# Constant matmuls between the opening scores of three attentions and ahead of the expert router's transposes

## The edit

In the first seven pairs of each `attend`, two constant products follow each `first`, so 28 in each attention; the bank is O, which the first `mix` clears before it is used. In the expert block 18 constant products into bank 5 stand after the ninth spread of the scan's state and before the wait for the ranked weights. The arguments `lead` and `beside` are added, and no call gives them.

```diff
+            SPARE = {"l0": 4, "l1": 4, "f2": 4}
+
-            def attend(names, tail=None):
+            def attend(names, tail=None, lead=None):
...
                     if at >= LAG:
                         lap(names, at - LAG, front)
                     else:
                         front(0)
+                        idle(SPARE[name], 2)
                         front(1)
+                        if lead:
+                            lead(at)
+                        idle(SPARE[name], 2)
...
                 up(0)
                 spread_state(8)
+                idle(5, 18)
                 router_weights("m2", E2, 7)
                 up(1)
...
-            def attend(names):
+            def attend(names, beside=None):
...
                             m += 1
+                            if beside:
+                                beside(m)
```

## What the kernel has to compute

```
# l0: plain attention; l1 adds a bias by distance; f0 and f2 are causal
scores = einsum('bhqd,bhkd->bhqk', q, k) * scale      # + bias / causal mask
attn   = softmax(scores, axis=-1)
out    = einsum('bhqk,bhkd->bhqd', attn, v)
...
# third layer's expert block, after its attention f2
logits = h2 @ Wr + br
top1   = argmax(logits, axis=-1)
u      = einsum('td,edf->tef', xt, W1) + b1           # 8 experts
act    = u1 * sigmoid(u2)
y      = take_along_axis(einsum('teh,ehd->ted', act, W2) + b2, top1, 1)
```

## Baseline

| what | value |
|---|---|
| time, median of three | 9180.76 us |
| the profiled execution | 9179.03 us, span 9177.2 us |
| busy share of the span | PE 77%, DVE 62%, ACT 45%, POOL 22% |
| mean granted TensorE clock | 0.881 of full speed |
| first scores of l0 (L530), 64 calls' first matmuls between 3505.9 and 3547.0 us | 372 to 631 ns, median 602 ns |
| constant products (L484), whole span | x1440, 388.2 us busy, 382 ns mean |
| maxima (L1061), whole span | x2048, 1992.9 us busy |

### Profiler output for the unedited kernel

The page is one execution under the profiler, slowest core; times in us unless marked ns, Lnnn a source line. Parts: engine busy times, 40 slices in busy tenths (PEclk is TensorE's granted clock), DMA queues, the critical chain, the costliest instruction groups (busy, mean ns, idle before and its releaser), DMA issues. The chain is left out here.

```text
span 9177.2 us, 127284 instructions
## 1 busy us (share of the span) xinstructions
PE 7095.5 (77%) x50616; PEld 3234.5 (35%) x50808; DVE 5677.5 (62%) x7323; ACT 4137.9 (45%) x7813; POOL 2005.1 (22%) x2180
## 2 busy tenths in 40 slices
PE   6778777787777877778777777877777777787777
PEld 2333333333333433333333333333333333333333
DVE  5575665746657476574755747557475574755757
ACT  3435444354443444444444444444444544445444
POOL 1131221312113131131311313113131121312203
PEclk8889888898888988889898888888889889888889
DMA  1000000000000000000010000100001000000000
GB/s 61 19 25 15 17 19 19 26 14 17 19 28 18 13 17 21 26 18 16 13 29 18 18 19 10 29 18 18 19 10 29 18 18 19 17 23 17 19 18 19
DMA packets 168542, 185.08 MB, mean 20 GB/s; under 512 B 29534, under 2 KB 164990, under 8 KB 165342
## 3 DMA queue, kind: packets, MB, share of 16 engines
q1 hardware_dynamic: 167902, 176.30, 6.4%
HBM read 47.49 MB, written 4.19 MB: 6 GB/s over the span
## 5 line engine op out<-in xcount | busy, mean ns | idle before, releaser
L1630 ACT ACTIVATE B<-psum 128x512 f32<-128x512 f32 (+3 forms) x4096 | 1877.2, 519 | 1716.2 <-PE psum L573 661.5
L1061 DVE TENSOR_REDUCE neg_maxes<-psum 128x2 f32<-128x1024 f32 (+3 forms) x2048 | 1992.9, 1021 | 744.0 <-PE psum L536 391.5
L472 PE MATMUL psum<-B,wall 128*128 128x512 f32 (+3 forms) x4264 | 1644.6, 533 | 821.0 <-POOL B L2032 311.4
L472 PEld LDWEIGHTS psum<-B,wall 128*128 128x128 f32 (+1 forms) x4264 | 780.3, 231 | 1473.5 <-issue 544.2
L598 PE MATMUL psum<-B,V 128*18 128x512 f32 (+3 forms) x8192 | 964.2, 544 | 16.9 <-ACT B L1630 16.9
L1992 POOL TENSOR_TENSOR B<-B 128x512 f32<-128x512 f32 x512 | 645.1, 1268 | 990.2 <-DVE B L1393 990.2
L1942 POOL CAST peak_parts<-peakT 16x128 bf16<-16x128 f32 x256 | 71.5, 279 | 3078.4 <-DVE peakT L1072 3078.4
L571 PE MATMUL psum<-Q,K 64*128 64x512 bf16 (+3 forms) x2048 | 528.3, 321 | 71.4 <-ACT B L1630 41.2
L472 PE MATMUL psum<-B,Q 128*128 128x512 f32 x1024 | 556.9, 671 | 33.5 <-DVE wT L1439 33.5
L533 PE MATMUL psum<-K,Q 64*128 64x128 bf16 (+3 forms) x2048 | 430.2, 342 | 180.8 <-DVE neg_maxes L1061 98.3
L1051 DVE TENSOR_TENSOR B<-B 128x512 f32<-128x512 f32 x128 | 88.2, 689 | 626.9 <-ACT B L1643 626.9
(11 more groups left out here) (345 smaller groups left out, 12525.3 us busy)
## 6 DMA issues: line engine op xcount, KB each, us to landing
K<-kp SPq DMA_DIRECT2D x390, 128.0 KB, 2.6
Q<-qp SPq DMA_DIRECT2D x294, 128.0 KB, 2.6
Q<-in_w SPq DMA_DIRECT2D x16, 2048.0 KB, 7.3
Q<-B SPq DMA_DIRECT2D x96, 128.0 KB, 2.4
Q<-peak_parts SPq DMA_DIRECT2D x768, 4.0 KB
K<-B SPq DMA_DIRECT2D x48, 128.0 KB, 2.5
K<-pair SPq DMA_DIRECT2D x48, 128.0 KB, 2.4
N<-in_x SPq DMA_DIRECT2D x17, 256.0 KB, 3.6
```

The costliest lines, as they stand in the source:

```text
L472: return te.matmul(dst, lhsT, rhs, start=first, stop=last)
L1061: v.tensor_reduce(neg_maxes[:, :].rearrange("p (g f x) -> p g f x", g=GROUPS, f=2)[:, g, :, k], ring(n)[:, :, 0:w], AX.X, ALU.max, negate= ...
L1630: fn(prob[:, u % 2, j, lo:T], second_bank(m)[:, lo:T], ACT.Exp).then_inc(exped, 1)
```

## A guess before measuring

VectorE's maxima were to pace the openings, TensorE the laps once second scores join; the terms, 7.8 us a batch or 125 us over 16, were discounted to about 90 us off, giving 9090 us, between 9030 and 9150.

## Measured

The kernel needs nearly the same time, 0.3% less.

The changed kernel takes 9146.82 us, the median of five runs (9135.04 to 9150.13), against 9180.76 us (9161.47 to 9187.27). The ratio is 0.997, with a 95% interval of 0.9956 to 0.9984: about 34 us less, 2.1 us a batch, where 90 us were forecast. The profiled execution took 9146.82 us.

What follows compares the result with a forecast made beforehand.

Steps and rivals of the forecast that it cites:

- TensorE is slow in the openings and the constants bring the clock up: Openings: TensorE idles about half the time at clock 0.50; two constants beside a first score keep it 70 to 80% busy.
- The router, 1 us off: Router: 18 products put copied weights 2.6 us later; warm second products and next 3.5 us of steps leave 1 us off.
- l0, 2.5 us off: l0's opening, per batch: VectorE's 3.27 us wait at the laps goes, less up to 0.9 us for constants at 0.50.
- the cold start: l0's opening: the first two or three pairs, at clock 0.50, pay up to 0.9 us for two constants.
- l1, 2.3 us off: l1's opening, per batch: it enters warm, and its first 5 us of laps at 0.50 halve, 2.3 us off.
- f2 (causal attention), 2 us off: f2's opening, per batch: first peaks about 1.5 us later, 3.5 us won from 8.6 us of laps at 0.50.
- The sum and its discount: Whole kernel: 7.8 us a batch, times 16 is 125 us, cut to about 90 us as some gains meet another wait.
- The forecast of slower: Clock stays 0.50 in l0 and f2; l0 loses 4.8 us, f2 10, router 2.6; about 9420 us; slower by over 0.3%: 0.06.

## Looking back

### Why the prediction was right in direction and wrong in size

**The main cause.** (l0, l1 and f2 are the attentions whose first seven pairs got the constants; a peak is the maxima of one group, turned and copied.) The changed kernel gained 34 us and not about 90, first of all because the 18 constants at the router stand in front of the transposes on the path to the end. They put the copied weights 2.86 us later, and the warm clock gives only 2.51 us of it back in the expert steps. With 6 in place of 18 and nothing else changed, the kernel took 9071.37 us against 9174.32 of the kernel before, ratio 0.9883 (0.9859 to 0.9907), where the one with 18 had 0.997 (0.9956 to 0.9984); VectorE's wait for the transposes fell from 43.5 us to 3.5 us over the span, and the stretches from f2's last peak through the expert steps took together 2.48 us less than before and not 1.07 us more. That is 3.55 us a batch, 57 us of the some 80 us between the two ratios; the rest fell in stretches that the edit doesn't touch, 0.56 us a batch in l0 and 0.80 in f0's tail among them. Between two kernels without the constants of the first four pairs of l0 and f2, the same step from 18 to 6 took the ratio from 0.9995 to 0.9888. The second cause is as large by the stretches, and no run tests it by itself: l0 gave 0.27 us a batch where 2.5 were forecast.

**TensorE is slow in the openings and the constants bring the clock up: right in the openings, wrong at l0's laps.** The granted clock was 1.00 in l0's, l1's and f2's openings where it had been 0.50, its mean rose from 0.881 to 0.931. But in l0 it fell again in the second lap (a lap is a step in which second scores join the first ones), in 12 of 15 batches. The Trainium skill (TensorE: Matmul & The Clock Gate, Part 1) has matmuls of 512 columns start 427 ns apart at 1.2 GHz and 216 ns apart at 2.4 GHz. The trace agrees: 18 constants took 4.05 us at a clock of 1.00, which is 17 steps of 216 ns and 379 ns for the last, and two at 0.50 took 1.04 us where one took 0.63.

**The router, 1 us off: the step that failed, with the wrong sign.** It said that the 18 products hold the copied weights up by 2.6 us and that warm products win 3.6 us. Measured: 2.86 us later and 2.51 us won, 0.35 us more a batch, and 1.07 with the 0.72 us by which the stretch ahead of the constants is longer, a term that the sum did not have. So the delay was about right (the 18 lasted 4.05 us in the batch shown, 4.5 forecast), and so were the 4 products behind (1.98 us, 1.8 forecast). What was wrong is what came after: the next steps, which were to run warm, did not all do so. From 4 to 8 us behind the copied weights the clock was below 1.00 in 12 of 15 batches, with a mean of 0.70. With 6 constants it was so in 3 of 15, with a mean of 0.92. That is not the number 6 by itself: with 6 and the openings' early constants left out it was so in 9 of 15; what decides it no run shows. And the number 18 was taken as given; what was needed to be warm was never asked. With 6 the weights came 0.31 us later and the steps won 3.58 us, the very size that the prediction had.

**l0, 2.5 us off: the second step that failed.** The forecast took VectorE's whole wait of 3.27 us at the first laps off, as if the clock made all of it. Measured, l0 came out 0.27 us shorter, and 0.68 to 0.99 in three other kernels with the same constants. In 12 of 15 batches the clock fell in the second lap (its mean was 0.72 to 0.76 in the 6 us ahead of the wait's end), and 2.62 to 2.87 us of the wait stayed. In the 3 in which it was at 1.00 there, 1.33 us stayed: the turned maxima, second scores and the first `mix` stand in TensorE's order ahead of the next first scores. In the 2 us ahead of this place TensorE did nearly the same in a batch with the fall and in one without it (1.11 and 1.04 us busy), so what it did there doesn't tell them apart. With 6 constants at the router the clock was at 1.00 there in 13 of 15 batches, with the same constants in l0. And the cold start costs 0.78 us, as was said (up to 0.9).

**l1, 2.3 us off: the mechanism right, the size not.** It gave 1.58 us, and 1.58 to 1.59 in four more traces, the most stable term. It starts warm, so no constant holds a maximum up: the first peak came at the same time to 0.01 us. The forecast halved 5 us of laps, but what could be won was VectorE's waiting from the first to the second peak, 1.98 us a batch before and 0.51 after; with the clock at 1.00 VectorE sets the pace there (in a window of 2 us VectorE is busy 1.97 and TensorE 1.43, where before it was 1.00 and 2.00). And the stretch behind l1, without constants, came out 0.75 us longer.

**f2 (causal attention), 2 us off: the delay right, the gain mis-sized.** The first peak came 1.64 us later (1.5 forecast), the laps won 2.88 us (3.5 forecast), together 1.24. VectorE's maxima there, after:

```profile
3244.23 2.10 DVE L1068 TENSOR_REDUCE neg_maxes<-psum 128x2 f32<-128x256 f32 x3
3246.98 1.72 DVE L1068 TENSOR_REDUCE neg_maxes<-psum 128x2 f32<-128x1024 f32 x2 [0.66 <-PE psum L536]
3249.68 0.69 DVE L1068 TENSOR_REDUCE neg_maxes<-psum 128x2 f32<-128x512 f32 x1 [0.97 <-PE psum L536]
3251.00 2.47 DVE L1068 TENSOR_REDUCE neg_maxes<-psum 128x2 f32<-128x768 f32 x3 [0.63 <-PE psum L536]
```

Gaps of 0.66, 0.97 and 0.63 us stand where causal maxima are shorter than a first score with two constants. Leaving out the constants of the first four pairs of l0 and f2 brought the first peaks back to their old time, but the kernel took 9172.55 us against 9174.32 (ratio 0.9995, 0.9982 to 1.0009): the delay at the first peaks is not what the total hangs on.

**The sum and its discount.** 7.8 us a batch became 2.02 us: 2.2 us lost in l0, 0.7 in l1, 0.8 in f2 and 2.1 at the router. Taking 125 us down to 90 for waits unnamed was too little: one of the terms had its sign wrong, and of the 2.82 us that l1 and f2 gave, the stretches right behind them took 1.47 back. The forecast of slower, with a clock that stays at 0.50 in the openings in spite of the constants, did not come about in any trace.

### What to carry to other kernels

Constant products that keep TensorE's clock up are free only while TensorE would have waited longer than they last: count them by the wait that they fill, at the duration they have at the clock they start with (two left VectorE 0.97 us without a maximum in f2 at 0.50; at 1.00 one costs 0.23 us), and put none behind the moment at which the awaited operand is ready. Here 6 in front of the transposes did all that 18 did for the transposes and the products behind them, for 0.9% less time; fewer than 6 with all the opening constants, and 6 alone, were not run. Look at every batch and not at one: the batch that shows a wait of 1.33 us stood for 3 of 15. And when a wait is to be taken off by a faster engine, look for the part of it that is order and not speed.

### What the runs showed of the hardware that was not expected

The clock is low in other stretches by turns, in kernels that don't touch them. f0's tail, from f0's last peak to VectorE's first step on l0's projected output, takes 20.0 us with the granted clock at 1.00 throughout, 21.2 to 21.5 at a mean of 0.92, 24.8 to 25.0 at 0.72 or 0.73 and 28.7 to 29.0 at 0.53 to 0.58, and nothing between, in the first 15 batches of all eleven profiles. In the ten profiles after the first, its mean came out between 1.98 us shorter and 2.05 us longer a batch than before, also where only three constants a batch were added elsewhere (1.20 us shorter, at a ratio of 1.0004). The kernel before itself had medians of 9180.76, 9160.95, 9157.02 and 9174.32 us in four sets of runs, and one kernel, with l0's constants alone, had ratios of 1.0082 and 1.0022 in two sets whose intervals do not meet. The Trainium skill (TensorE: Matmul & The Clock Gate, Part 1) says that the number of matmuls at the lower clock differs from run to run of one kernel. In these traces already the batches of one execution differ: in the kernel before they took 562.8 to 573.4 us for the same instructions. So gains of 0.2% by constants alone were not to be judged from totals, and better from the time between two given instructions, with the spread over the batches beside it: 0.01 us up to l1's first peak, 1.6 us up to f0's last peak in the changed kernel. With l0's constants alone f0's tail is at its longest in 4 and in 6 of 15 batches in two profiles, each time behind an l0 that ran its shortest; in the changed kernel that is so in 1, and in all other kernels in none. Why it is more seldom in company stays open.
